# Block sums of a chunk's weights one chunk later, and the load of batch 1's x and other extras one chunk further back in the queue

### Which function is being tuned?

```python
def _gemma_mlp(x, gate_w, up_w, down_w):
    g = einsum('bsh,hi->bsi', x, gate_w)
    u = einsum('bsh,hi->bsi', x, up_w)
    return einsum('bsi,ih->bsh', gelu(g, approximate=True) * u, down_w)

# layer 0: the shared expert, plus the two experts that the router picks for a batch, weighted
x = x + _L0_cond_ref(x, cond_8, skill_gate, skill_up, skill_down, shared_gate, shared_up, shared_down)
# layer 1: base weight plus low-rank terms; layers 2 and 3: masked mixtures of 8 weight matrices
x = x + _L1_cond_ref(...)
x = x + _L2_cond_ref(...)
x = x + _L3_cond_ref(...)
```

### Which lines change?

GpSimd's wait before the sums of chunk c is for one more finished `h_low`, and the block of loads for layers 1 to 3 and batch 1 is issued in the pass of the sync engine's loop for chunk 4, behind that chunk's weights, not in the pass for chunk 3.

```diff
@@ sync engine
                 load_gate_up(c, expert[c // CPE])
                 load_down(c - 2, expert[(c - 2) // CPE])
-                if c == WS:
+                if c == WS + 1:
                     for q in range(GS):
                         load_g(q)
                     for t in range(HALVES):
                         sp.dma_start(x[:, 1, :, half(t)], xT[1, t]).then_inc(x1_in[t], 16)
...
@@ GpSimd, gate_up_sums(c)
                 if c >= PLAIN + 2:
-                    pool.wait_ge(hl_done[1], c - PLAIN - 1)
+                    pool.wait_ge(hl_done[1], c - PLAIN)
                 step(pool.tensor_tensor(gu_raw[:, s, E1:E3 + 1, :], gu_raw[:, s, U1:G0 + 1, :],
                                         gu_raw[:, s, U0:U0 + 1, :].to_broadcast([P, 2, P]), ALU.subtract))
```

### Where does the old version spend its time?

The page is one execution under the profiler, slowest core; times in us unless marked ns, Lnnn a source line. Parts: engine busy times, 40 slices in busy tenths (PEclk is TensorE's granted clock), DMA queues, the critical chain, the costliest instruction groups (busy, mean ns, idle before and its releaser), DMA issues.

```text
span 388.6 us, 5899 instructions
## 1 busy us (share of the span) xinstructions
PE 384.4 (99%) x1718; PEld 317.0 (82%) x1718; DVE 324.3 (83%) x515; ACT 263.2 (68%) x478; POOL 84.6 (22%) x152
## 2 busy tenths in 40 slices
PE   8999999999999999999999999999999999999997
PEld 4878888888888888888888888888888888888886
DVE  4978899899899888888978888998897867898764
ACT  6677667767777666675677667566676666777645
POOL 0446212211311221221131113112211122211000
PEclk9999999999999999999999999999999999999999
DMA  5931212312222232231231113222211111200005
GB/s 189 333 116 55 68 42 68 101 50 68 88 63 67 62 116 67 73 105 42 68 82 42 40 40 89 90 67 62 62 40 43 41 54 47 64 16 16 13 16 201
DMA packets 19856, 28.84 MB, mean 74 GB/s; under 512 B 2672, under 2 KB 9456, under 8 KB 19824
## 3 DMA queue, kind: packets, MB, share of 16 engines
q1 hardware_dynamic: 19248, 27.73, 23.2%
q10 hardware_dynamic: 576, 0.73, 0.6%
HBM read 26.36 MB, written 2.10 MB: 73 GB/s over the span
## 4 chain that ended last, share of the span: by engine, by line
PE 92%; DMA 3%; SPq 3%; POOL 1%; issue 1%; ACT 0%; DVE 0%; ACTq 0%; POOLq 0%
PE gate L913 11%; PE gate L914 11%; PE gate L915 11%; PE acc L913 11%; PE acc L914 11%; PE acc L915 11%; PE up_odd L914 4%; PE up_odd L915 4%; PE up_odd L913 4%; PE up_even L914 4%; PE up_even L913 4%; PE up_even L915 4%; DMA gu_raw<-w_gate_up 2%; DMA x<-xT 1%; SPq L318 1%
## 5 line engine op out<-in xcount | busy, mean ns | idle before, releaser
L417 ACT ACTIVATE gelu<-gate 128x512 f32<-128x512 f32 x96 | 58.2, 607 | 49.8 <-PE gate L915 49.8
L357 POOL TENSOR_TENSOR gu_raw<-gu_raw 128x256 f32<-128x256 f32 x47 | 34.9, 742 | 260.3 <-DVE h_low L661 237.3
L913 PE MATMUL gate<-xb_high,gu_high 128*128 128x512 f32 x194 | 75.6, 390 | 0.2 <-ACT gelu L417 0.2
L915 PE MATMUL gate<-xb_low,gu_high 128*128 128x512 f32 x194 | 75.5, 389 | 0.0
L914 PE MATMUL gate<-xb_high,gu_low 128*128 128x512 f32 x194 | 75.5, 389 | 0.0
L913 PE MATMUL acc<-h_high,dn_high 128*128 128x512 f32 x192 | 74.9, 390 | 0.0
L914 PE MATMUL acc<-h_high,dn_low 128*128 128x512 f32 x192 | 74.8, 390 | 0.0
L915 PE MATMUL acc<-h_low,dn_high 128*128 128x512 f32 x192 | 74.7, 389 | 0.0
L667 DVE TENSOR_TENSOR gate<-gate,t 128x512 f32<-128x512 f32 x47 | 32.9, 699 | 31.7 <-ACT p L451 31.7
L632 DVE TENSOR_TENSOR gu_low<-gu_raw,gu_high 128x896 fp32r<-128x896 f32 (+1 forms) x49 | 52.8, 1080 | 0.4
L402 ACT CAST gu_high<-gu_raw 128x896 fp32r<-128x896 f32 x47 | 45.3, 964 | 1.4 <-POOL gu_raw L360 1.4
(11 more groups left out here) (164 smaller groups left out, 671.2 us busy)
## 6 DMA issues: line engine op xcount, KB each, us to landing
gu_raw<-w_gate_up SPq DMA_DIRECT2D x48, 256.0 KB, 2.8
dn_raw<-w_down SPq DMA_DIRECT2D x48, 128.0 KB, 2.0
g<-mix SPq DMA_DIRECT2D x16, 256.0 KB, 2.9
x<-xT SPq DMA_DIRECT2D x2, 512.0 KB, 7.0
outT<-y SPq DMA_DIRECT2D x4, 256.0 KB, 2.0
x<-xT ACTq DMA_DIRECT2D x2, 256.0 KB, 4.2
x<-xT SPq DMA_DIRECT2D x2, 256.0 KB, 4.6
m<-masks SPq DMA_DIRECT2D x1, 512.0 KB
```

Source lines behind the costliest of these rows:

```text
L357: step(pool.tensor_tensor(gu_raw[:, s, E1:E3 + 1, :], gu_raw[:, s, U1:G0 + 1, :], gu_raw[:, s, U0:U0 + 1, :].to_broadcast([P, 2, P]), ALU. ...
L417: act.activation(gelu[:, t, :], (bank_x, bank_z)[t][:], ACT.Gelu_apprx_tanh).then_inc(gelu_done[t], 1)
L913: pe.matmul(out, w_high, v_high, start=start, stop=False, skip_group_check=True)
L915: return pe.matmul(out, w_high, v_low, start=False, stop=stop, skip_group_check=True)
```

### How long did it take before?

| what | value |
|---|---|
| median of 3 runs | 390.33 us (390.01 to 391.75) |
| the profiled execution | 390.39 us, its span 388.6 us, granted clock 1.0 |
| TensorE matmul busy | 384.4 us, 99% of the span |
| VectorE, ScalarE, GpSimd busy | 324.3 us, 263.2 us, 84.6 us |
| TensorE's share of the chain that ended last | 92% |
| GpSimd's wait for `gu_raw` from memory, first 60 us | 23.0 us in 3 waits |
| VectorE's `h_low` of chunk 1, second token half | starts at 20.57 us, takes 0.68 us |
| ScalarE's `dn_high` of chunk 2, first half of the loop's first iteration | starts at 24.10 us, takes 0.41 us |
| DMA rate by fortieths of the span, the first four | 189, 333, 116, 55 GB/s |

### Faster or slower?

The kernel needs nearly the same time, 0.43% more.

The changed kernel takes 392.18 us, median of 8 runs (392.00 to 392.39), beside 390.14 us for the kernel before in the same comparison. The ratio is 1.0043, with a 95% interval of 1.0029 to 1.0058: slower by about 2.0 us, where 389.9 us was forecast.

What follows compares the result with a forecast made beforehand. The prediction took TensorE, busy 99% of the span, to set the end. Giving back one stall of 0.4 us, with the late cast's wait absorbed, took 390.33 us to 389.9 us, range 389.2 to 391.2 us.

Steps and rivals of the forecast that it cites:

- What bounds the kernel: Whole span: TensorE, busy 99%, sets the end, so the change can only give back a TensorE stall or make one.
- The stall given back: TensorE's matmuls awaiting chunk 4's gelu: weights queued behind the extras cause a 0.56 us gap; it goes, gaining 0.4 us.
- The extras come later and nothing early needs them: Loads issued behind chunk 4's weights: the extras come some 5 us later, and nothing early needs them.
- The late cast: ScalarE's cast near 203.6 us: waits perhaps 0.1 us for GpSimd's sums, taken up by 0.55 us idle before the next gelu.
- The way to the other side: Iterations with two extra VectorE operations: late cast delays `gu_low`, then next sums; 25 at 0.15 us give 394 us; chance 0.07.

### Why was the prediction wrong?

The change was forecast to end at 389.9 us, between 389.2 and 391.2 us, and ended at 392.18 us, against 390.14 us before. The main cause is that GpSimd's later wait closes a loop through three engines: GpSimd's sums, ScalarE's cast of them, then VectorE's `gu_low` and all that VectorE does from there to the next `h_low`, which releases the next sums. In chunks 8 to 19, where VectorE has extra operations (mixture terms, sums or splits of x) in the loop, a turn takes 7.57 to 7.93 us, while TensorE needs 7.48 us a chunk. The loop sets the pace of some 16 chunks and costs about 2.2 us there. With the mixture terms and the sums of x moved ahead of `gu_low` on VectorE, and the rest of the change kept, the kernel took 390.09 us and every chunk up to 27 went back to 7.48 us. With GpSimd's release set 0.60 us later in the same iteration it took 413.50 us, and chunks 10 to 18 took 8.16 to 8.26 us.

- What bounds the kernel. It was said that TensorE sets the end, so a change can only give back a stall or make a new one. That held.
- The stall given back. Before, chunk 4's weights came behind the extras (the loads of layers 1 to 3 and batch 1), and a gap of TensorE near 27 us was put down to that; it was to go, for 0.4 us. It went: the changed kernel is 0.51 us ahead at chunk 4. With the loads moved alone the trace is 0.44 us ahead to the end, though the times (390.16 us against 390.35 us) can't tell that from nothing. The reason given was part of it. Late weights put GpSimd's last sum beside VectorE's `gu_low`, where it took 1.41 us and not 0.46 us. With the wait moved alone, in the one profiled execution GpSimd began on these weights only 0.18 us sooner, and there was no gap.
- The extras come later and nothing early needs them. That held: with the loads moved alone no chunk from the fourth on was slower than before by more than 0.03 us.
- The late cast. This is the step that failed. ScalarE's cast was to wait perhaps 0.1 us for the new sums, and the 0.55 us that ScalarE idles before its next gelu were to take that up. Both numbers were read at one iteration, near 203 us, and followed on ScalarE alone. At that iteration it held: the changed kernel's cast near 205 us waits for nothing. The cast's other reader is VectorE. Its `gu_low` waits for the cast, and the hidden product, the next `h_low` and the next sums stand behind `gu_low` in order. In the iterations from chunk 6 to 19 VectorE has no idle time between `gu_low` and the hidden product, so the delay comes round again: in place of 0.1 us the cast of chunk 8 waits 0.35 us, those of chunks 9 to 20 wait 0.44 to 0.54 us.
- The way to the other side. The prediction named this loop, "a loop of nearly a period", put it at 394 us by an estimate of 0.15 us in 25 iterations, and gave slower by over 0.5% a chance of 0.07 (it came out slower by 0.43%). The mechanism was the right one, with the size 1.7 times too high (3.75 us against some 2.2 us). What was missing was the sum of its terms: the timeline of the kernel before has the durations near 82 to 90 us: 1.82 us for the sums, 0.97 us for the cast, 3.94 us from `gu_low` to `h_low`, 0.82 us for `h_low` and the way to GpSimd. They add up to 7.55 us, more than TensorE's 7.48 us a chunk.

The Trainium skill, in "Perfetto Trace Analysis", section "Identifying the Most-Contended Engine", says that TensorE's matmul busy share is no good measure of how close a kernel is to its roofline, the least time that it could take. The trace agrees: the turn from 83.02 to 90.60 us of the changed kernel counts as busy throughout, 7.58 of 7.58 us, though it lasts 0.10 us longer than TensorE needs.

### What carries over to other kernels?

Before an engine's release is moved later, follow what it feeds through every engine until it comes back to the release, add up the durations, and compare the sum with the time of one iteration of the bottleneck; slack on one branch says nothing about the other. Do it at the fullest iteration, not at a typical one. Operations that are not on such a loop belong where an engine waits for the loop, not behind the wait: here moving two kinds of them won back what the later wait had cost.

### What did the runs show of the hardware?

Where a sum on GpSimd ran beside VectorE's `gu_low`, which reads two operands from on-chip memory, one of the two took longer, and which one turned on a tenth of a microsecond. With starts of 24.45 us (GpSimd) and 24.46 us (VectorE) GpSimd took 1.41 us in place of 0.46 us and VectorE its usual 1.08 us. With starts of 24.27 us and 24.38 us GpSimd took 0.46 us and VectorE 1.30 us.

The Trainium skill, in "SBUF — State Buffer", section "Who interferes with whom", says that a VectorE instruction with two inputs from there contends with a GpSimd instruction that reads it; its section "SBUF: two separate sides" says that the first to start keeps the other out for its whole length. The second pair of starts agrees on who waits: GpSimd was first and took its usual time, VectorE took 0.22 us longer. In the first pair the two starts are 0.01 us apart in the records, and GpSimd, recorded as first, was the one held up, so the recorded start does not settle who was first.
